# Attention kernel over 4096 nodes: ELU in wide operations, a new order of the row epilogue, and the last chunk's epilogue in two groups of two blocks

## The diff under test

The ELU takes its quotient in one wide VectorE product with a broadcast reciprocal, one wide exponential on ScalarE, and a minimum with subtraction and a maximum on VectorE, in place of scaled operations block by block on ScalarE. The shift by one goes, and with it the bias operands of the squares and of the later exponential. The tail stages stand behind other tiles. The x loads are issued first, the weights by ScalarE's queue; two adjacency tiles are issued at once and the rest after the second x load. The last tile is loaded in four pieces and masked and multiplied block by block. The last chunk's tail runs as two groups (4 and 5) of two blocks each, phase by phase in turns, with a store for each. The core of the diff:

```diff
+GROUP = CHUNK[:-1] + [CHUNK[-1] // 2, CHUNK[-1] // 2]
+GROUPS = len(GROUP)
+GROUP_FIRST = [sum(GROUP[:g]) for g in range(GROUPS)]
+GROUP_OFFSET = OFFSET[:-1] + [0, 2]
+GROUP_BANK = [0] * (GROUPS - 1) + [1]
...
-WIDE_TAIL = {(0, 4): 0, (0, 7): 1, (0, 9): 2, (0, 10): 3, (0, 11): 4, (0, 15): 5, (1, 0): 6, (1, 1): 7, (1, 2): 8}
-AFTER_TILE = {(c + 1 + later, k): [(c, stage)] for c in range(2) for (later, k), stage in WIDE_TAIL.items()}
-for place, stages in {
-    (3, 2): [(2, 0)],
-    (3, 4): [(2, 1)], (3, 5): [(2, 2)], (3, 6): [(2, 3)], (3, 7): [(2, 4)],
-    (4, 1): [(2, 5), (3, 0)], (4, 2): [(2, 6)], (4, 3): [(2, 7), (2, 8), (3, 1)], (4, 4): [(3, 2)],
-    (4, 5): [(3, 3), (3, 4)], (4, 7): [(3, 5), (3, 6), (3, 7), (3, 8)] + [(4, stage) for stage in STAGES],
-}.items():
-    AFTER_TILE[place] = AFTER_TILE.get(place, []) + stages
+WIDE_TAIL = {3: [0], 5: [1], 7: [2], 8: [3], 9: [4], 13: [5], 14: [6], 15: [7, 8]}
+AFTER_TILE = {(c + 1, k): [(c, stage) for stage in stages] for c in range(2) for k, stages in WIDE_TAIL.items()}
+AFTER_TILE |= {
+    (3, 1): [(2, 0)], (3, 2): [(2, 1)], (3, 4): [(2, 2)], (3, 5): [(2, 3)], (3, 6): [(2, 4)],
+    (4, 2): [(2, 5), (3, 0)], (4, 3): [(2, 6), (3, 1)], (4, 4): [(2, 7), (2, 8), (3, 2)], (4, 5): [(3, 3)],
+    (4, 6): [(3, 4)],
+    (4, 7): [(3, 5), (3, 6), (4, 0), (5, 0), (4, 1), (5, 1), (3, 7), (4, 2), (5, 2), (3, 8)]
+            + [(g, stage) for stage in range(3, 9) for g in (4, 5)]}
 SCALAR_ORDER = [(c, phase) for c in range(2) for phase in PHASES]
-SCALAR_ORDER += [(2, phase) for phase in range(7)] + [(3, 0), (2, 7), (3, 1), (2, 8)]
-SCALAR_ORDER += [(3, phase) for phase in range(2, 9)] + [(4, phase) for phase in PHASES]
+SCALAR_ORDER += [(2, phase) for phase in range(6)] + [(3, 0), (2, 6), (2, 7), (3, 1), (2, 8)]
+SCALAR_ORDER += [(3, phase) for phase in range(2, 8)] + [(4, 0), (5, 0), (3, 8)]
+SCALAR_ORDER += [(g, phase) for phase in range(1, 9) for g in (4, 5)]
...
+        def parts_of(n, bank):
+            if n == 2:
+                return [(1, range(n), Z[:, bank, 0:n])]
+            return [(h, range(h * n // 2, (h + 1) * n // 2), Z[:, h, 0:n // 2]) for h in range(2)]
...
-                for h in range(2):
+                for h, blocks, rows_T in parts:
                     eng.wait_ge(tm, mb + (h + 1))
-                    step(eng.reciprocal(s["rden"][:, h * n // 2:(h + 1) * n // 2], Z[:, h, 0:n // 2, 0]))
+                    B = slice(blocks[0], blocks[-1] + 1)
+                    step(eng.reciprocal(s["rden"][:, B], rows_T[:, :, 0]), once)
+                for h, blocks, rows_T in parts:
+                    own(f"rden{h}")
+                    B = slice(blocks[0], blocks[-1] + 1)
+                    step(eng.tensor_tensor(yo[:, B, :], rows_T, s["rden"][:, B].to_broadcast([P, len(blocks), D]),
+                                           op=ALU.mult), once)
             if 1 in stages:
-                if not lean:
-                    own("rden1")
-                    for turn, h in enumerate((1, 0)):
-                        if turn:
-                            eng.wait_ge(ta, ab + A["e0"])
-                        for b in halves_of[h]:
-                            ins = eng.tensor_scalar(out=yo[:, b, :], in0=Z_block(n, b), scalar1=s["rden"][:, b:b + 1],
-                                                    scalar2=1.0, op0=ALU.mult, op1=ALU.add)
-                        ins.then_inc(z1_done, 1)
-                    eng.wait_ge(z1_done, 2)
-                for h, blocks in enumerate(halves_of):
+                for h, blocks, _ in parts:
                     eng.wait_ge(ta, ab + A[f"e{h}"])
                     B = slice(blocks[0], blocks[-1] + 1)
-                    step(eng.scalar_tensor_tensor(out=yo[:, B, :], in0=Eo[:, B, :], scalar=1.0, in1=yo[:, B, :],
-                                                  op0=ALU.min, op1=ALU.max))
+                    step(eng.tensor_scalar(out=Eo[:, B, :], in0=Eo[:, B, :], scalar1=1.0, scalar2=-1.0,
+                                           op0=ALU.min, op1=ALU.add), 3 if once == 2 else 1)
+                    own(f"em{h}")
+                    step(eng.tensor_tensor(yo[:, B, :], yo[:, B, :], Eo[:, B, :], op=ALU.max),
+                         2 if h == 1 and lean else 1)
+                if not lean:
+                    own("y1")
+                    square_sums(yo, "q", halves_of[1])
...
-                own("f")
-                step(eng.tensor_scalar(out=s["nf"], in0=s["f"], scalar1=-1.0, scalar2=None, op0=ALU.mult))
...
-                for h in range(2):
-                    I = slice(h * n * P // 2, (h + 1) * n * P // 2)
-                    step(eng.activation(accSo[:, I], acc_src[:, I], ACT.Identity, bias=hmean[:, :]))
+                for h, blocks, _ in parts:
+                    I = slice(blocks[0] * P, (blocks[-1] + 1) * P)
+                    step(eng.activation(accSo[:, I], acc_src[:, I], ACT.Identity, bias=hmean[:, :]), once)
             if 1 in phases:
-                for h, blocks in enumerate(halves_of):
-                    eng.wait_ge(td, vb + V[f"rden{h}"])
-                    if h == 1 and not lean:
-                        eng.wait_ge(z1_done, 1)
-                    for b in blocks:
-                        ins = eng.activation(Eo[:, b, :], Z_block(n, b), ACT.Exp, scale=s["rden"][:, b:b + 1])
-                        if lean:
-                            ins = eng.activation(yo[:, b, :], Z_block(n, b), ACT.Identity,
-                                                 scale=s["rden"][:, b:b + 1], bias=1.0)
-                    step(ins)
+                for h, blocks, _ in parts:
+                    eng.wait_ge(td, vb + V[f"z{h}"])
+                    B = slice(blocks[0], blocks[-1] + 1)
+                    step(eng.activation(Eo[:, B, :], yo[:, B, :], ACT.Exp), once)
             if 2 in phases:
-                eng.wait_ge(td, vb + V["y0"])
-                square_sums(yo, "q", halves_of[0], minus_one[:, :])
-                eng.wait_ge(td, vb + V["y1"])
-                step(square_sums(yo, "q", halves_of[1], minus_one[:, :]))
+                eng.wait_ge(td, vb + V["y0" if once == 1 else "y1"])
+                ins = square_sums(yo, "q", halves_of[0])
+                if lean:
+                    eng.wait_ge(td, vb + V["y1"])
+                    ins = square_sums(yo, "q", halves_of[1])
+                step(ins)
...
-                eng.wait_ge(td, vb + V["nf"])
+                eng.wait_ge(td, vb + V["f"])
                 for b in range(n):
-                    ins = eng.activation(yo[:, b, :], yo[:, b, :], ACT.Exp, scale=s["f"][:, b:b + 1],
-                                         bias=s["nf"][:, b:b + 1])
+                    ins = eng.activation(yo[:, b, :], yo[:, b, :], ACT.Exp, scale=s["f"][:, b:b + 1])
...
-            eng.wait_ge(x_in[0], 16)
-            for tile in range(SLOTS):
+            for tile in range(2):
                 load(tile)
-            for tile in range(SLOTS, TILES):
+            eng.wait_ge(x_in[1], 16)
+            for tile in range(2, SLOTS):
+                load(tile)
+            for tile in range(SLOTS, TILES - 1):
                 eng.wait_ge(masked, tile - SLOTS + 1)
                 load(tile)
+            last = TILES - 1
+            eng.wait_ge(masked, last - SLOTS + 1)
+            for j in range(PER[-1]):
+                part = slice(j * CHUNK[-1] * P, (j + 1) * CHUNK[-1] * P)
+                eng.dma_start(raw[:, last % SLOTS, part], adj_t[last][:, part]).then_inc(piece_in[j], 16)
...
+                if tile < TILES - 1:
+                    eng.wait_ge(raw_in[tile % SLOTS], 16 * (tile // SLOTS + 1))
                 if tile >= MASKS:
                     eng.wait_ge(mm_done, tile - MASKS + 1)
                 for j in range(PER[c_i]):
                     b = k * PER[c_i] + j
+                    if tile == TILES - 1:
+                        eng.wait_ge(piece_in[j], 16)
                     ins = eng.tensor_scalar(out=by_block(masks, tile % MASKS, c_i)[:, j, :],
                                             in0=by_block(raw, tile % SLOTS, c_i)[:, j, :],
                                             scalar1=0.0, scalar2=w_bf[:, b:b + 1], op0=ALU.is_gt, op1=ALU.mult)
-                ins.then_inc(masked, 1)
+                    if c_i == CHUNKS - 1:
+                        ins.then_inc(block_masked, 1)
+                if c_i < CHUNKS - 1:
+                    ins.then_inc(masked, 1)
...
-                    if k == 1:
+                    if k == (1 if c_i < 3 else 0):
                         tail_tensor(eng, CHUNK[before], OFFSET[before], main[before])
-                    eng.wait_ge(masked, TILE0[c_i] + k + 1)
+                    if c_i < CHUNKS - 1:
+                        eng.wait_ge(masked, TILE0[c_i] + k + 1)
                     for j in range(PER[c_i]):
+                        if c_i == CHUNKS - 1:
...
-            tail_tensor(eng, CHUNK[-1], OFFSET[-1], main[-1])
+            for g in (CHUNKS - 1, CHUNKS):
```

(132 more changed lines are left out.)

## The computation

```python
e = h @ a_att[:F_] + (h @ a_att[F_:]).T
att = jnp.where(adj > 0, e, MASK_FILL)
att = jax.nn.softmax(att, axis=1)
h_prime = att @ h
emb = jax.nn.elu(h_prime)
emb = proj(emb, c)
out = expmap0(jax.nn.sigmoid(logmap0(emb, c)), c)
...
h = jnp.maximum(_layernorm(x, axis=-1), 0.0)
x = x + _L0_gnn_ref(h, adj, 1, L0_gnn_W_gcn, L0_gnn_W_att, L0_gnn_a_att)
```

## The kernel as it stood

| | before |
|---|---|
| time, median of 3 runs (lowest, highest) | 197.24 us (197.07, 197.5) |
| the profiled execution's own time, its span | 198.09 us, 196.2 us |
| PE, DVE, ACT busy | 152.6, 126.3, 102.6 us |
| adjacency loads in the DMA queues | 33.56 MB, 85.4% of 16 engines' span |
| adjacency loads in the chain that ended last | 22.0% |

### One profiled run, no edit

The page is one execution under the profiler, slowest core; times in us unless marked ns, Lnnn a source line. Parts: engine busy times, 40 slices in busy tenths (PEclk is TensorE's granted clock), DMA queues, the critical chain, the costliest instruction groups (busy, mean ns, idle before and its releaser), DMA issues.

```text
span 196.2 us, 2703 instructions
## 1 busy us (share of the span) xinstructions
PE 152.6 (78%) x780; PEld 84.8 (43%) x780; DVE 126.3 (64%) x518; ACT 102.6 (52%) x396; POOL 43.6 (22%) x73
## 2 busy tenths in 40 slices
PE   0689994279999999999999999999778559971000
PEld 0579993125655655544445444445223123330000
DVE  0999976699997420689095836338777439848332
ACT  2239995189000003877902952942493991585650
POOL 2892000028886220335123322000000000000000
PEclk9999999658999999999999999999999966997555
DMA  5999999999999999999999999999999999144001
GB/s 153 325 213 214 214 213 213 214 213 213 214 214 214 213 216 211 214 214 213 215 214 214 214 213 216 211 214 213 213 212 214 216 211 206 27 193 181 0 2 55
DMA packets 10672, 38.07 MB, mean 194 GB/s; under 512 B 1184, under 2 KB 1312, under 8 KB 10656
## 3 DMA queue, kind: packets, MB, share of 16 engines
q0 software_dynamic: 9216, 33.56, 85.4%
q1 hardware_dynamic: 1440, 4.33, 6.2%
HBM read 69.34 MB, written 2.10 MB: 364 GB/s over the span
## 4 chain that ended last, share of the span: by engine, by line
PE 27%; DMA 24%; ACT 23%; DVE 20%; issue 3%; POOL 0%; DVEq 0%
DMA raw<-in_adj_t_dram 22%; PE acc L970 16%; ACT E L457 7%; DVE masks L705 5%; ACT y L494 3%; DVE xs L347 3%; PE spare L957 3%; ACT acc L806 2%; DMA xs<-in_x_dram 2%; ACT E L472 2%; ACT y L474 2%; PE Z L919 2%; PE acc L919 2%; DVE masks L570 2%; PE acc L910 1%
## 5 line engine op out<-in xcount | busy, mean ns | idle before, releaser
L970 PE MATMUL acc<-masks,split 128*128 128x512 bf16 x512 | 120.2, 390 | 6.7 <-DVE masks L705 6.7
L970 PEld LDWEIGHTS acc<-masks,split 128*128 128x128 f16 x512 | 50.6, 103 | 68.2 <-DVE masks L705 11.9
L705 DVE TENSOR_SCALAR masks<-raw,w_bf 128x1024 bf16<-128x1024 bf16 (+1 forms) x160 | 59.4, 427 | 20.9 <-DMA raw<-in_adj_t_dram 15.6
L536 POOL DMA_DIRECT2D raw<-in_adj_t_dram x64 | 42.6, 694 | 77.5 <-DVE masks L705 70.2
L472 ACT ACTIVATE E<-Z,s_rden 128x128 f32<-128x128 f32 x32 | 12.6, 401 | 8.0 <-DVE s_rden L355 7.9
L494 ACT ACTIVATE y<-y,s_nf,s_f 128x128 f32<-128x128 f32 x32 | 12.9, 481 | 4.5 <-DVE s_nf L402 4.5
L457 ACT ACTIVATE E<-y,minus_one 128x127 f32<-128x127 f32 x32 | 12.5, 436 | 4.5 <-DVE y L371 4.5
L869 ACT ACTIVATE hmean<-spare 128x1 f32<-128x1 f32 x1 | 0.2, 171 | 27.5 <-PE spare L957 27.5
L474 ACT ACTIVATE y<-Z,s_rden 128x128 f32<-128x128 f32 x28 | 11.5, 412 | 0.0
L957 PEld LDWEIGHTS spare<-c_gr,H 128*128 128x128 f32 x64 | 10.2, 200 | 2.5 <-issue 0.3
L570 DVE BATCH_NORM_STATS2 masks<-xs 128x6 f32<-128x128 f32 x32 | 6.6, 279 | 5.1 <-DMA xs<-in_x_dram 5.1
(11 more groups left out here) (134 smaller groups left out, 151.8 us busy)
## 6 DMA issues: line engine op xcount, KB each, us to landing
raw<-in_adj_t_dram POOLq DMA_DIRECT2D x64, 512.0 KB, 37.1
xs<-in_x_dram SPq DMA_DIRECT2D x4, 512.0 KB, 6.9
out_dram<-xs SPq DMA_DIRECT2D x3, 512.0 KB, 3.6
out_dram<-xs SPq DMA_DIRECT2D x2, 256.0 KB, 2.0
masks<-in_weights_dram SPq DMA_DIRECT2D x1, 128.5 KB, 4.2
```

The source lines that it names most:

```text
L536: eng.dma_start(raw[:, tile % SLOTS, :], adj_t[tile]).then_inc(raw_in[tile % SLOTS], 16)
L705: ins = eng.tensor_scalar(out=by_block(masks, tile % MASKS, c_i)[:, j, :], in0=by_block(raw, tile % SLOTS, c_i)[:, j, :], scalar1=0.0, sca ...
L970: ins = nc.tensor.matmul(sums[c_i][:, I], part[:, b, :], m[:, I], start=(part is hi and b == 0), stop=(part is lo and b == NB - 1))
```

## Forecast, written ahead of the run

The adjacency stream was taken to bound the kernel until about 150 us, then the last chunks' tails. The terms -2.2 + 1.6 - 0.2 gave -0.8 us on the span, taken as -1.0 us: 196.2 us, range 193.9 to 198.2.

## Timing with the edit

Run time went down by 0.64%.

| | before | after |
|---|---|---|
| time, median (lowest to highest, 4 runs each) | 197.37 us (197.07 to 197.62) | 196.06 us (196.01 to 196.26) |
| ratio after to before, 95% interval | | 0.9936 (0.9919 to 0.9953) |
| span of the profiled execution | 196.2 us | 194.3 us |
| PE, DVE, ACT busy | 152.6, 126.3, 102.6 us | 148.0, 135.1, 87.4 us |
| chunk 4's tile 0 is masked from | 152.11 us | 150.91 us |

The kernel is faster by 0.64%. ScalarE lost 15.2 us of work and VectorE gained 8.8 us, yet the time fell by 1.31 us only. The traces say where it came from: the last tail starts 3.78 us earlier, takes 1.01 us longer (16.50 us against 15.49), and from its last row operation to the end of the span 4.5 us pass instead of 3.6.

What follows compares the result with a forecast made beforehand.

Steps and rivals of the forecast that it cites:

- The tail's start: Last chunk's tail: starts about 2.2 us earlier, from chunk 3's earlier exponentials and the earlier copies of chunk 4's sums.
- slack in the stream: Adjacency stream: some slack was assumed, so the -0.8 us on the span was taken as -1.0 us.
- The wide ELU relieves ScalarE and lets chunk 2's tail move ahead by some 4 us: Chunk 2's tail: moves ahead some 4 us as ScalarE is relieved, so VectorE's 3.34 us wait should go.
- Chunk 3's exponentials start 1 us earlier: Chunk 3's tail: still waits for late tiles, so its exponentials, at 171.33 us before, start only 1 us earlier.
- The early adjacency issue: Start of the loads: moves the stream by perhaps 0.5 us, included in the estimate; DMA engines were already nearly full.
- Copying the sums before chunk 3's last step: ScalarE's order near the end: copying chunk 4's sums before chunk 3's last ScalarE step takes away roughly another 1.2 us.
- Two groups pay the small dependent operations twice: Last chunk's tail: two groups in lockstep save little, so it takes 17.1 us, 1.6 us longer than 15.49.
- A smaller last store gives back 0.2 us: End of the kernel: a smaller last store shortens the span by 0.2 us.
- The way to the other side: Chunk 3's tail starts no earlier; 1.2 us of reordering against 2.5 us longer lockstep, near 198.4 us; chance of slower 0.19.

## Review

### Why the prediction was right, and where its terms were not

**The main cause.** The kernel got faster because the last chunk's tail starts 3.78 us earlier (177.11 to 173.33 us), and 3.24 us of that come from three rearrangements and not from less work: the new start of the loads, the new places and orders of the tail stages, and the copies of the last sums ahead of chunk 3's last ScalarE phase. Put back alone they gave 197.40, 197.23 and 196.92 us instead of 196.06; with all three put back the tail starts at 176.57 us and the kernel takes 199.40 us, more than the 197.37 us of before, since the split of the last tail is still in. That split took 1.9 us of the gain back: with one group the kernel took 194.15 us.

**The total.** Forecast 196.2 us, measured 196.06 us, faster as forecast. That the number is this close is partly luck. The tail's start was put at 2.2 us earlier and is 3.78 us earlier; the tail was put at 1.6 us longer and is 1.01 us longer; the end of the store was put at 0.2 us shorter and is 0.9 us longer. So the span was put at 0.8 us shorter and is 1.9 us shorter, the third error taking back part of the first two. The medians differ by 1.31 us only, since the profiled execution of the kernel before lay 0.7 us above its median. The last 0.2 us of the forecast, for slack in the stream, came from no row.

**The wide ELU relieves ScalarE and lets chunk 2's tail move ahead by some 4 us.** The move is right: chunk 2's exponentials start at 147.23 us instead of 151.13, and the 3.34 us wait of VectorE is gone. The reason given is wrong. With the old ELU back in chunks 0 to 3 the exponentials start at 147.03 us and the kernel takes 196.06 us, the same time. With the wide ELU kept but the old places back, VectorE waits 2.55 us again and the kernel takes 197.23 us. ScalarE had idle time ahead of the exponentials (1.71 us after the change, 1.46 with the old ELU), in which it waited for a VectorE stage; what held that stage was its place in VectorE's list, behind a mask tile.

**Chunk 3's exponentials start 1 us earlier, since its tail still waits for late tiles.** They start 2.56 us earlier (171.33 to 168.77). This is the term that was sized too small. With the old places put back they start at 170.09 us, with the old start of the loads at 170.02, so each carried about 1.3 us of it. The reason given is not what the trace shows either: from tile 3 of chunk 4 on VectorE does not wait for tiles, it is busy for 9.98 of the 10.50 us up to these exponentials.

**The early adjacency issue moves the stream by perhaps 0.5 us, as the DMA engines were already nearly full.** Sized too small: tile 0 of chunk 4 is masked 1.20 us earlier after the change. With the old load start put back it was masked 0.89 us later again, tile 3 1.24 us and the sums copies 1.25 us later, and the time was 1.34 us higher. A busy share near nine tenths did not mean that nothing could be gained at the start.

**Copying the sums before chunk 3's last step takes away roughly 1.2 us.** Right in kind, near in size: 0.86 us in time and 1.00 us in the place of the copies when put back alone.

**Two groups pay the small dependent operations twice, so the last tail is 1.6 us longer.** Right in kind. Against the old tail it is 1.01 us, but the fair comparison is one group with the rest of the change: 14.58 us, so the split costs 1.92 us in the tail, and 1.91 us in time (196.06 against 194.15). The prediction's base, the old 15.49 us, left out what the rest of the change saves in the last tail with one group, 0.91 us, which was not taken apart.

What the new form of the ELU does shorten is one kind of operation behind it: without the shift by one the later exponentials of the blocks lose their bias operand, and their mean falls from 481 to 389 ns. The Trainium skill, "ScalarE: Activation LUTs", section "What ACT_TABLE_LOAD costs", states about 93 ns for each operand that is read per partition; the trace agrees, with 92 ns.

**A smaller last store gives back 0.2 us.** Wrong: 4.5 us pass between the last row operation and the end of the span, where 3.6 us passed before. The size of the store does not explain it, since 4.3 us pass with one group and one store of the old size, 256 KB. That store landed 2.7 us after its issue, where it took 2.0 us before; the second of the two 128 KB stores took 2.7 us as well. Why is open.

**The way to the other side**, that VectorE's added operations eat what ScalarE saved and chunk 3's tail starts no earlier, is half right. With the old ELU back chunk 3's exponentials start 0.36 us earlier, since VectorE has less to do, and take 0.37 us longer: the two cancel, and the wide ELU is worth nothing there. The tail starts earlier all the same, by the places and the loads.

### What to carry to other kernels

Where engines run fixed lists that wait for each other, look first at what a stage stands behind, and only then at its length: here the wide ELU of four chunks, 14.9 us less work on ScalarE, bought nothing, and standing the stages behind other tiles, with ScalarE's order and the transposes to match, bought 1.2 us. Before splitting a serial chain of small operations into interleaved groups, add up which of its operations shrink when halved; steps of 0.16 to 0.2 us on a few columns do not, and in lockstep each group waits for the other (group 4's squares stood 1.4 us behind the step that they need). Judge such a bundle part by part: its one losing part cost 1.9 us of a possible 3.2 us (197.37 to 194.15).

### What the runs showed of the hardware

The loads gained at a start that looked full. In the first 20 us the DMA engines moved this after the change, then before it, then after it with the old start of the loads put back (busy share in tenths for each of 40 equal slices of 0 to 20 us, and the totals):

```profile
DMA  0004488999999999999999999999999999999999
...
DMA packets 1382, 4.68 MB, mean 234 GB/s; under 512 B 144, under 2 KB 272, under 8 KB 1382
```

```profile
DMA  0002799599999989989999899999999999999999
...
DMA packets 1341, 4.51 MB, mean 226 GB/s; under 512 B 143, under 2 KB 271, under 8 KB 1341
```

```profile
DMA  0002999979999999998999999999999999999999
...
DMA packets 1344, 4.53 MB, mean 226 GB/s; under 512 B 143, under 2 KB 271, under 8 KB 1344
```

The new start moves 0.15 to 0.17 MB more. At the 214 GB/s that the stream keeps afterwards this is worth 0.7 to 0.8 us, an estimate from these rows, and the first load of x lands only 0.36 us later (VectorE's first step at 5.50 us instead of 5.14). The dips do not explain it: with the old start put back the digits stand at nine nearly throughout and the total is still the smaller one. So the busy tenths alone do not tell how much was moved. Which part of the new order moves more was not taken apart.

The fixed part of a small operation is large beside its elements: 0.42 us for 256 columns on ScalarE against 0.63 us for 512, which leaves some 0.21 us for no columns at all (an estimate from these two), and 0.16 to 0.17 us on VectorE for two columns or four. The Trainium skill, "Perfetto Trace Analysis", section "Optimizing Scalar/DVE Operations", says that each instruction on these engines pays an overhead and that grouping into larger ones can improve throughput where the engine is saturated. The two last tails, 16.50 us in halves and 14.58 us whole, agree on the overhead; they show that it also counts where the engines are not saturated, as VectorE was busy for 72% and ScalarE for 51% of the tail in halves.
